# Six turns of the cached attention written out on every engine in place of a loop of three rounds of two turns

## The chip, the cores and the metric

The kernel runs on one core of one Trainium2 chip. The core has five engines that run streams of instructions of their own: TensorE (PE in the profile, with its weight loads as PEld), VectorE (DVE), ScalarE (ACT), GpSimd (POOL) and SyncE (SP), which here issues most of the transfers. They meet only at semaphores. Measured is the device time of one execution in microseconds, as the median of several runs.

## The reference

The model is one block over 32 sequences of 64 rows of 512 floats. It has an attention with a cache of earlier keys and values (8 query heads, 4 key heads, a window of 256), a causal attention over the 64 rows of each sequence, a matrix chosen per sequence among 16 experts, and a routed layer over the 8 best rows of each sequence. All is in 32-bit floats. Cut to what matters here:

```python
# cached attention, per sequence: q, k, v from x, normed and turned by position
k_all = k_blocks[block_tables]; v_all = v_blocks[block_tables]
scores = einsum('bghtd,bgsd->bghts', qg, k_all) / 16          # allowed: 256 last positions
o = einsum('bghts,bgsd->bghtd', softmax(scores), v_all) @ Wo
# causal attention over the sequence's own rows, 16 heads of 32
x1 = x + (softmax(mask(q @ k.T / sqrt(32))) @ v) @ Wo + bo    # q, k, v from o
# expert and routed layer
xe = x1 @ W[id[b]] + b[id[b]]
out = x1 + ffn_on_top_8_rows(xe)
```

## The kernel before

The 32 sequences are handled as 16 pairs, a pair being 128 rows, one per partition. A *turn* takes two pairs (PT = 2), so there are TURNS = 8 turns. Ahead of the turns stand a stage that projects queries, keys and values of all pairs, and one that multiplies weights together (up to about 213 us of the trace). Behind them stands the routed layer (from about 740 us).

In a turn d three things are interleaved on every engine, in an order written by hand in five functions `turn`, one per engine:

- the causal attention, expert and outputs of turn d (key_columns L683, query_columns L692, self_scores L702, values L711, turn_self_probs L718, weigh_self_values L726, turn_outputs L733, project_outputs L739, turn_rows_of_x L745, expert L754 on TensorE);
- most of the cached attention of turn d + 1, in eight steps `attend(d + 1, m)` (scores L645, transposed probabilities L667, weighted values L656 on TensorE; masking with a row minimum L1454, reciprocal L1461 and scaling L1464 on VectorE; exponential L1104 and copies on ScalarE);
- the first steps of turn d + 2: keys transposed (L633), its first scores, its gathers (L1717 on GpSimd) and its queries. The argument `ahead` says whether turns d + 1 and d + 2 exist (2, 1 or 0).

The step that the text speaks of most lies in the middle of a turn. VectorE sums the rows of the causal probabilities (L1542) and inverts the sums (L1544), for both pairs, and then masks the two scores of `attend(d + 1, 4)` at L1454. TensorE, having turned the probabilities (L718), cannot write the next scores (L645) into the same banks before both maskings are done.

Every wait is for a semaphore that has reached a count. `Signal.at(turn, n)` gives the count as turn times a step plus a number. Turns 0 to 5 stand in a loop of three rounds of two turns on each engine (L531 SyncE, L856 TensorE, L1212 ScalarE, L1587 VectorE, L1806 GpSimd), in which the turn's number is `i * 2 + u` with `i` in a register: the count of each wait, and the place of each slice that depends on the turn, is then worked out by register operations when the engine gets there, and a conditional jump leads back. Turns 6 and 7 are written out behind the loop with constants, turn 6 with `ahead` 1.

Of the kernel before, what the change touches and what calls it, by code (L numbers as in the profile page):

```python
# [39 lines left out]
TURNS = PAIRS // PT  # L40
# [48 lines left out]
def block_kernel(nc, a, out):  # L89

    ctx = ExitStack()
    with ctx:
# [328 lines left out]
        def _(sp):  # L421
# [87 lines left out]
            def store_turn(i):  # L509
                for j in range(PT):  # L510
                    sp.wait_ge(hid.sem, hid.at(i, j + 1))
                    sp.dma_start(xh_rows[bass.ds((i * PT + j) * P, P), :], xh[:, j]).then_inc(xh_stored[j], 16)
                    sp.wait_ge(out_add.sem, out_add.at(i, j + 1))
                    sp.dma_start(out[bass.ds(i * PT + j, 1)].rearrange("a p n -> p (a n)"), xr[:, j]).then_inc(out_stored[j], 16)
# [5 lines left out]
            def turn(d, ahead):  # L520
                if ahead >= 1:
                    load_queries(d + 1, 1)
                load_rows(d)
                if ahead >= 1:
                    sp.wait_ge(fresh[1], d * 80 + 160)
                    sp.sem_inc(s_passed, 1)
                load_experts(d)
                if ahead >= 2:
                    load_queries(d + 2, 0)

            with sp.Fori(0, (TURNS - 2) // 2) as i:  # L531
                for u in range(2):
                    turn(i * 2 + u, 2)
                    store_turn(i * 2 + u)
# [37 lines left out]
        def _(pe):  # L572
# [75 lines left out]
            def weigh_values(t, m):  # L648

                j, b = m // 4, m // 2 % 2  # L650
                pe.wait_ge(p_cop.sem, p_cop.at(t, 2 * m + 2))
                pe.wait_ge(o_cop.sem, o_cop.at(t, m))
                for c, tile in ((0, 0), (1, 1), (2, 4)) if b == 0 else ((1, 2), (2, 3), (0, 4)):
                    for g2 in range(2):
                        g = 2 * (m % 2) + g2
                        mm = pe.matmul(bank[4][64 * g2:64 * g2 + 64, 3 * P:4 * P], kv[:, j, tile, CG * CHD + g * CHD:CG * CHD + (g + 1) * CHD],  # L656
                                       pc_t[:, (2 * m + g2) % 4, c * P:(c + 1) * P], start=(tile in (0, 2)), stop=(tile == 4))
                mm.then_inc(pv_done.sem, 1)
# [194 lines left out]
            turn_keys(1, 0, (2, 3), (0, 1, 2))  # L853
            scores(1, 0)
            weigh_values(0, PAIRS_T - 1)
            with pe.Fori(0, (TURNS - 2) // 2) as i:  # L856
                for u in range(2):
                    turn(i * 2 + u, u, 2)
            turn(TURNS - 2, 0, 1)
# [141 lines left out]
        def _(act):  # L1001
# [110 lines left out]
            def copy_outputs(t, u, m):  # L1112
                n = m // 2
                act.wait_ge(pv_done.sem, pv_done.at(t, m + 1))
                nc.scalar.copy(o_t[u][:, 2 * (m % 2):2 * (m % 2) + 2, n * T:(n + 1) * T],
                               bank[4][:, 3 * P:4 * P].rearrange("p (c t) -> p c t", c=2)).then_inc(o_cop.sem, 1)
# [92 lines left out]
            exp_scores(1, 0)  # L1209
            exp_scores(1, 1)  # L1210
            copy_outputs(0, 0, PAIRS_T - 1)
            with act.Fori(0, (TURNS - 2) // 2) as i:  # L1212
                for u in range(2):
                    turn(i * 2 + u, u, 2)
            turn(TURNS - 2, 0, 1)
# [61 lines left out]
        def _(dve):  # L1277
# [188 lines left out]
            def attend(t, m):  # L1466

                for s in (2 * m, 2 * m + 1):
                    mask_scores(t, s)
                for s in (2 * m, 2 * m + 1):  # L1470
                    divide_probs(t, s)
# [112 lines left out]
            attend(0, 6)  # L1584
            attend(0, 7)
            attend(1, 0)
            with dve.Fori(0, (TURNS - 2) // 2) as i:  # L1587
                for u in range(2):
                    turn(i * 2 + u, 2)
            turn(TURNS - 2, 1)  # L1590
# [122 lines left out]
        def _(pool):  # L1713
# [46 lines left out]
            def first_masks(i):  # L1760
                nc.gpsimd.tensor_copy(turn_seen, first_seen[:, bass.ds(i * BT, BT)]).then_inc(seen_set.sem, 1)
                pool.wait_ge(seen_set.sem, seen_set.at(i, 1))
                make_mask(i, 0)
                make_mask(i, 1)
# [11 lines left out]
            def turn(d, ahead):  # L1776
                if ahead >= 1:
                    gather_cached(d + 1, 1)
                    gather_fresh(d + 1, 1)
                    make_mask(d + 1, 2)  # L1780
                add_output_bias(d)
                if ahead >= 1:
                    make_mask(d + 1, 3)
                if ahead >= 2:
                    gather_cached(d + 2, 0)
                    gather_fresh(d + 2, 0)
                    first_masks(d + 2)
                add_outputs(d)
# [14 lines left out]
            gather_cached(1, 0)  # L1803
            gather_fresh(1, 0)
            first_masks(1)
            with pool.Fori(0, (TURNS - 2) // 2) as i:  # L1806
                for u in range(2):
                    turn(i * 2 + u, 2)
            turn(TURNS - 2, 1)
# [113 lines left out]
```

## Time and profile before

| | before |
|---|---|
| median of 3 runs | 980.65 us (980.32 to 981.8) |
| the profiled execution | 977.1 us |
| its span, first to last instruction | 975.3 us |
| TensorE busy | 907.2 us, 93% |
| VectorE busy | 559.2 us, 57% |
| ScalarE busy | 393.5 us, 40% |
| GpSimd busy | 307.5 us, 32% |
| turns 0 to 5 (the loop) | 213.88 to 623.32 us |
| turn 6, turn 7 | from 623.32, from 688.48 us |
| mean granted clock of TensorE | 0.980 of full speed |

Register, jump and semaphore instructions do not count as busy. An idle time stands in brackets behind a row, with what ended it. "issue" there means that the profile shows nothing for which the engine waited. Instructions themselves are moved to the core by transfers, which the profile counts in queues of the kind "instruction": q8 holds those of TensorE (16 KB each), q14 those of the other engines.

### The profile page before, as it was taken

To read this page: it belongs to the slowest core of one execution; us is meant where nothing else is said; L and a number is where in the kernel's file an instruction comes from. 1 tells how busy PE (TensorE), PEld (TensorE's weight loads), DVE (VectorE), ACT (ScalarE), POOL (GpSimd) and SP (SyncE) were. 2 spreads that over 40 slices of the span, in tenths; PEclk is the share of its full clock that TensorE was granted. 3 is DMA by queue.
4 is the path that set the end of the run, shared out by engine and by line. 5 is a ranking of instruction groups with operands and counts; after the bars stand their busy time and mean duration, and the time that the engine had idled before them with its cause. 6 is when DMAs were issued, how large, how long until landed. Compare 5 with 4: busy or idle time off the path is not lost.

```text
span 975.3 us, 16803 instructions
## 1 busy us (share of the span) xinstructions
PE 907.2 (93%) x5242; PEld 558.7 (57%) x5242; DVE 559.2 (57%) x1372; ACT 393.5 (40%) x1424; POOL 307.5 (32%) x325
## 2 busy tenths in 40 slices
PE   6799998979999999999999999999984998999996
PEld 2344444557666666676476576666651445748862
DVE  5597851426738648458458377385463674606950
ACT  2678873434534534544435345344221014702100
POOL 6400046274354543562563564540203000000000
PEclk9899999979999999999999999999997999999998
DMA  6655342037236246246256264360764542023320
GB/s 203 186 183 171 143 162 79 12 104 229 68 122 218 74 147 212 56 155 210 80 171 191 88 220 119 137 214 1 239 258 162 203 145 105 1 87 143 120 83 22
DMA packets 48548, 134.64 MB, mean 138 GB/s; under 512 B 16011, under 2 KB 16107, under 8 KB 41058
## 3 DMA queue, kind: packets, MB, share of 16 engines
q1 hardware_dynamic: 30848, 97.62, 29.0%
q0 software_dynamic: 12576, 23.64, 8.5%
q10 hardware_dynamic: 5042, 12.33, 3.7%
q8 instruction: 47, 0.77, 0.3%
q14 instruction: 35, 0.29, 0.1%
HBM read 128.75 MB, written 21.55 MB: 154 GB/s over the span
## 4 chain that ended last, share of the span: by engine, by line
PE 72%; DVE 7%; issue 3%; ACT 2%; DMA 1%; POOL 0%; DVEq 0%; ACTq 0%; POOLq 0%
PE bank L683 6%; PE bank L754 6%; PE bank L974 6%; PE bank L909 6%; PE bank L692 6%; PE bank L739 6%; PE bank L711 5%; PE bank L656 4%; PE bank L667 4%; PE bank L645 4%; PE bank L619 4%; PE bank L960 3%; PE bank L996 3%; PE bank L702 3%; DVE arena L1542 2%
## 5 line engine op out<-in xcount | busy, mean ns | idle before, releaser
L585 PE MATMUL bank<-arena 128*128 128x512 f32 x256 | 116.5, 607 | 14.4 <-DMA arena<-in_w_qkv 8.3
L1104 ACT ACTIVATE arena<-arena 128x320 f32<-128x320 f32 x128 | 71.1, 560 | 111.3 <-DVE arena L1454 110.6
L1717 POOL DMA_INDIRECT arena<-kv_new,arena x80 | 80.5, 1006 | 35.0 <-issue 22.7
L585 PEld LDWEIGHTS bank<-arena 128*128 128x128 f32 x256 | 48.4, 195 | 72.3 <-issue 62.8
L1454 DVE CUSTOM_DVE_ANT_0 arena<-bank,arena 128x320 f32<-128x320 f32 x128 | 58.3, 489 | 45.9 <-PE bank L645 28.8
L1717 POOL DMA_INDIRECT arena<-in_cache,arena x64 | 65.8, 1028 | 29.5 <-issue 16.0
L1110 ACT COPY arena<-bank 128x384 f32<-128x384 f32 x128 | 60.0, 482 | 35.3 <-PE bank L667 35.0
L1823 POOL DMA_INDIRECT out<-arena x2 | 2.0, 1011 | 215.8 <-DVE arena L1708 215.8
L1774 POOL TENSOR_TENSOR arena<-arena 128x512 f32<-128x512 f32 x16 | 25.4, 1585 | 127.5 <-DVE arena L1513 127.5
L1756 POOL TENSOR_SCALAR arena<-arena 128x320 f32<-128x320 f32 x32 | 45.1, 1409 | 64.5 <-DVE arena L1454 61.0
L1464 DVE TENSOR_SCALAR arena<-arena 128x320 f32<-128x320 f32 x128 | 62.0, 485 | 4.5
L683 PE MATMUL bank<-arena 128*128 128x256 f32 x256 | 60.7, 394 | 3.5 <-issue 2.7
L645 PE MATMUL bank<-arena 64*128 64x320 f32 x256 | 52.4, 486 | 8.4 <-DVE arena L1454 7.5
L683 PEld LDWEIGHTS bank<-arena 128*128 128x128 f32 x256 | 49.5, 197 | 17.6 <-issue 10.5
L754 PE MATMUL bank<-arena 128*64 128x512 f32 x256 | 58.3, 598 | 0.4 <-ACT arena L1182 0.4
L711 PE MATMUL bank<-arena 128*64 128x256 f32 x512 | 58.5, 381 | 0.0
L656 PE MATMUL bank<-arena 128*64 128x128 f32 x768 | 56.9, 283 | 1.6 <-ACT arena L1110 1.6
L656 PEld LDWEIGHTS bank<-arena 128*64 128x64 f32 x768 | 41.4, 137 | 28.8 <-issue 26.5
L739 PE MATMUL bank<-arena 128*128 128x512 f32 x128 | 57.6, 593 | 0.1
L974 PE MATMUL bank<-arena 128*128 128x256 f32 (+1 forms) x288 | 56.2, 356 | 1.4 <-ACT arena L1228 1.4
L667 PE MATMUL bank<-arena 128*128 128x128 f32 x384 | 55.7, 281 | 1.9 <-DVE arena L1464 1.9
L909 PE MATMUL bank<-arena 128*128 128x512 f32 x128 | 57.1, 601 | 0.0
(191 smaller groups left out, 1660.5 us busy)
## 6 DMA issues: line engine op xcount, KB each, us to landing
arena<-in_w_exp SPq DMA_DIRECT2D x32, 1024.0 KB, 8.6
xh_rows<-arena SPq DMA_DIRECT2D x16, 512.0 KB, 2.7
arena<-in_f_qkv SPq DMA_DIRECT2D x8, 1024.0 KB, 9.6
arena<-in_w_main ACTq DMA_DIRECT2D x10, 512.0 KB
arena<-in_x_t ACTq DMA_DIRECT2D x16, 256.0 KB, 2.8
kv_new<-arena SPq DMA_DIRECT2D x16, 256.0 KB, 2.1
q_turned<-arena SPq DMA_DIRECT2D x16, 256.0 KB, 2.3
arena<-q_turned SPq DMA_DIRECT2D x16, 256.0 KB, 3.5
```

Source lines behind the costliest of these rows:

```text
L585: mm = pe.matmul(bank[2 * u + part][:], x_in[:, u, k, :], w_qkv[:, k, 512 * part:512 * part + 512], start=(k == 0), stop=(k == KD - 1))
L645: pe.matmul(bank[6 + g2][:, 0:SPAN], q_blk[rows, j, 2 * b + g, :], k_t[rows, j, g, b * SPAN:(b + 1) * SPAN], start=True, stop=True).then_i ...
L656: mm = pe.matmul(bank[4][64 * g2:64 * g2 + 64, 3 * P:4 * P], kv[:, j, tile, CG * CHD + g * CHD:CG * CHD + (g + 1) * CHD], pc_t[:, (2 * m + ...
L667: mm = pe.transpose(bank[4 + s % 2][:, c * P:(c + 1) * P], pc[:, s % 8, c * P:(c + 1) * P], ident)
L683: mm = pe.matmul(bank[m // 2][:, (m % 2) * TT:(m % 2 + 1) * TT], w_a_k[:, k, m * P:(m + 1) * P], o_t[u][:, k, :], start=(k == 0), stop=(k ...
L711: mm = pe.matmul(bank[2 + j][64 * r:64 * r + 64, 256 * b:256 * b + 256], o_t[u][:, k, n * T:(n + 1) * T], w_a_v[:, k, 256 * r:256 * r + 25 ...
L739: mm = pe.matmul(bank[j][:], oa_t[u][:, j, k, :], w_a_o[:, k, :], start=(k == 0), stop=(k == KD - 1))
L754: mm = pe.matmul(bank[2 + j][64 * b:64 * b + 64, :], x_t[:, j, k, b * T:(b + 1) * T], w_exp[:, 2 * j + b, k, :], start=(k == 0), stop=(k = ...
L909: mm = pe.matmul(bank[4 + use % 4][:], fh_t[:, k, n * P:(n + 1) * P], ring[:, c % RING, k, :], start=(k == 0), stop=(k == KD - 1))
L974: mm = pe.matmul(bank[(3, 4, 5, 0)[f % 4]][:, w * S + cols.start:w * S + cols.stop], ring[:, (c + w) % RING, k, (f % 4) * P:(f % 4 + 1) * ...
L1104: nc.scalar.activation(cols, cols, ACT.Exp, bias=neg_c[:, s % 4:s % 4 + 1], scale=-1.0, accum_out=sum_c[:, s % 4:s % 4 + 1]).then_inc(expe ...
L1717: return pool.indirect_dma_start(out=dst, out_offset=None, in_=table, in_offset=bass.IndirectOffsetOnAxis(ap=idx, axis=0), bounds_check=to ...
```

## The change

In each of the five loops the hardware loop is replaced by a loop of the program that writes the kernel. The turns' code is so written out six times, with the turn's number a constant. The functions `turn` stay as they are, and the diff is the whole of it:

```diff
@@ -528,7 +528,7 @@
-            with sp.Fori(0, (TURNS - 2) // 2) as i:
+            for i in range((TURNS - 2) // 2):
                 for u in range(2):
                     turn(i * 2 + u, 2)
                     store_turn(i * 2 + u)
@@ -853,7 +853,7 @@
-            with pe.Fori(0, (TURNS - 2) // 2) as i:
+            for i in range((TURNS - 2) // 2):
                 for u in range(2):
                     turn(i * 2 + u, u, 2)
@@ -1209,7 +1209,7 @@
-            with act.Fori(0, (TURNS - 2) // 2) as i:
+            for i in range((TURNS - 2) // 2):
@@ -1584,7 +1584,7 @@
-            with dve.Fori(0, (TURNS - 2) // 2) as i:
+            for i in range((TURNS - 2) // 2):
@@ -1803,7 +1803,7 @@
-            with pool.Fori(0, (TURNS - 2) // 2) as i:
+            for i in range((TURNS - 2) // 2):
```

On TensorE, where one turn ends and the next begins after the second turn of a round, the order before was this (ISA stands for several register operations in one instruction; waits are not shown):

```order
L656 MATMUL bank<-arena 64x128 x6
L640 ISA
L641 REGISTER_ALU
L642 REGISTER_ALU
L645 MATMUL bank<-arena 128x320 x2
L754 MATMUL bank<-arena 64x512 x8
L856 REGISTER_ALU
L856 COMPARE_AND_BRANCH
```

The jump leads back to L680 and L683. Written out, the same place reads:

```order
L656 MATMUL bank<-arena 64x128 x6
L645 MATMUL bank<-arena 128x320 x2
L754 MATMUL bank<-arena 64x512 x8
L683 MATMUL bank<-arena 128x256 x16
L645 MATMUL bank<-arena 128x320 x2
L667 MATMUL bank<-arena 128x128 x6
```

The register operations, the comparison and the jump are gone, and the matmuls stand in the order in which they ran before.

On VectorE, in the middle of a turn (from the sums of the causal probabilities to the scaling of the cached ones), the order before was this; L1454 shows a masking and the reading of its row minimum:

```order
L1542 TENSOR_REDUCE arena<-arena 128x16
L1544 RECIPROCAL arena<-arena 128x16
L1448 REGISTER_ALU
L1450 REGISTER_ALU
L1454 ISA arena<-bank,arena 128x320
L1454 ISA arena 128x1
L1448 REGISTER_ALU
L1454 ISA arena<-bank,arena 128x320
L1454 ISA arena 128x1
L1460 REGISTER_ALU
L1461 RECIPROCAL arena<-arena 128x1
```

And this is what stands there now:

```order
L1542 TENSOR_REDUCE arena<-arena 128x16
L1544 RECIPROCAL arena<-arena 128x16
L1454 ISA arena<-bank,arena 128x320
L1454 ISA arena 128x1
L1454 ISA arena<-bank,arena 128x320
L1454 ISA arena 128x1
L1461 RECIPROCAL arena<-arena 128x1
```

Four register operations have gone from between the reciprocals and nothing has changed places. TensorE's stream grows from 1892 to 3004 rows of the order's count, VectorE's from 1036 to 1351.

## Rows read from the trace of the kernel before

**Rows 1.** The page, busy us (share of the span) and number of instructions.

```profile
PE 907.2 (93%) x5242; PEld 558.7 (57%) x5242; DVE 559.2 (57%) x1372; ACT 393.5 (40%) x1424; POOL 307.5 (32%) x325
```

**Rows 2.** The page, the chain that ended last, by engine.

```profile
PE 72%; DVE 7%; issue 3%; ACT 2%; DMA 1%; POOL 0%; DVEq 0%; ACTq 0%; POOLq 0%
```

**Rows 3.** Waits of TensorE, 213.88 to 623.32 us: total us, times, longest.

```profile
PE bank L645 <- DVE arena L1454: 6.6, 6, 1.3
PE bank L683 <- issue: 2.7, 4, 1.1
```

**Rows 4.** Turns 0 to 6 as windows: length, busy us (instructions), clock, DMA share, GB/s.

```profile
core 0: us, PE busy (x) PEld busy (x) DVE busy (x) ACT busy (x) POOL busy (x), PEclk, DMA share, GB/s
213.88:283.47 69.59, 68.69 (x501) 45.47 (x501) 38.92 (x100) 29.81 (x80) 31.83 (x34) 0.96 0.39 122
283.47:351.60 68.13, 66.22 (x502) 43.66 (x501) 42.86 (x104) 29.70 (x80) 33.99 (x37) 1.00 0.45 148
351.60:419.30 67.70, 66.40 (x500) 43.56 (x500) 41.85 (x103) 29.69 (x80) 34.13 (x37) 1.00 0.47 149
419.30:487.85 68.55, 66.22 (x502) 43.65 (x501) 43.72 (x105) 29.70 (x80) 34.26 (x38) 1.00 0.46 147
487.85:555.91 68.06, 66.39 (x500) 43.55 (x500) 40.83 (x102) 29.70 (x80) 33.86 (x37) 1.00 0.46 148
555.91:623.32 67.41, 66.16 (x503) 43.66 (x501) 42.13 (x103) 29.69 (x80) 33.98 (x37) 1.00 0.46 149
623.32:688.48 65.16, 63.92 (x488) 42.39 (x486) 40.02 (x95) 27.04 (x73) 20.23 (x20) 1.00 0.38 129
```

**Rows 5.** Chain in order of time at both jumps: start us, us, what.

```profile
350.96 0.64 issue
351.60 2.43 PE bank L683 x10
354.03 0.23 issue
...
486.77 1.08 issue
...
490.28 0.78 issue
```

**Rows 6.** Instruction queue, 348 to 364, then 416 to 432: packets, MB, share.

```profile
q8 instruction: 3, 0.05, 1.1%
...
q8 instruction: 1, 0.02, 0.4%
```

**Rows 7.** TensorE in order of time, the wait before L645, turns 4, 5, 6.

```profile
526.63 0.81 PE L645 MATMUL bank<-arena 64*128 64x320 f32 x4 [0.89 <-DVE arena L1454]
...
594.02 0.81 PE L645 MATMUL bank<-arena 64*128 64x320 f32 x4 [1.25 <-DVE arena L1454]
...
661.00 0.81 PE L645 MATMUL bank<-arena 64*128 64x320 f32 x4 [0.83 <-DVE arena L1454]
```

**Rows 8.** VectorE in order of time, the two maskings, turns 4, 5, 6.

```profile
525.66 0.49 DVE L1454 CUSTOM_DVE_ANT_0 arena<-bank,arena 128x320 f32<-128x320 f32 x1 [0.19 <-issue]
...
526.08 0.49 DVE L1454 CUSTOM_DVE_ANT_0 arena<-bank,arena 128x320 f32<-128x320 f32 x1
...
592.70 0.49 DVE L1454 CUSTOM_DVE_ANT_0 arena<-bank,arena 128x320 f32<-128x320 f32 x1 [0.19 <-issue]
...
593.46 0.49 DVE L1454 CUSTOM_DVE_ANT_0 arena<-bank,arena 128x320 f32<-128x320 f32 x1 [0.27 <-issue]
...
659.94 0.49 DVE L1454 CUSTOM_DVE_ANT_0 arena<-bank,arena 128x320 f32<-128x320 f32 x1
...
660.36 0.49 DVE L1454 CUSTOM_DVE_ANT_0 arena<-bank,arena 128x320 f32<-128x320 f32 x1
```

**Rows 9.** Instruction queue, 593.8 to 595.2: packets, MB, share.

```profile
q14 instruction: 1, 0.01, 1.4%
```

**Rows 10.** Instruction queues, 213.88 to 623.32, then TensorE's, 556 to 623.

```profile
q8 instruction: 31, 0.51, 0.5%
q14 instruction: 18, 0.15, 0.1%
...
q8 instruction: 4, 0.07, 0.4%
```

## The prediction

> **What bounds the kernel now.** I read the page's busy shares first, then the chain that ended last, then the idle time of TensorE turn by turn. The reader should see three things. TensorE is busy 907.2 us, 93% of the span [rows 1]. The chain that ended last is 72% TensorE, and 3% of it is "issue", time in which an engine waits for nothing that the profile shows [rows 2]. And in the six turns of the loop, 213.88 to 623.32 us, TensorE waits in two ways: 6.6 us before L645 for VectorE's masking at L1454 (once a turn, six times) and 2.7 us before L683 for nothing ("issue", four times) [rows 3]; a third, shorter one stands once before the first L683, for ScalarE, and is not touched. All else in these turns is matmul after matmul. So a turn's length is its matmuls plus those waits, and what the change is worth must be read in the first two.
>
> The turns are laid side by side in [rows 4]: 69.59, 68.13, 67.70, 68.55, 68.06, 67.41 us for turns 0 to 5, which are the loop's, and 65.16 for turn 6, which stands written out behind the loop already. Turn 6 is the sample of what the change makes of the others: the same code, with constants in its waits, less the part that prepares the turn after next. Turn 5 is the sample of a loop turn with no jump back at either end. Turn 0 has its own reason to be long: its granted clock is 0.96 in the mean, and TensorE had stood waiting for gathers shortly before it. The change touches nothing of that.
>
> **The change part by part.** All waits, their order and all tiles stay. What goes is (a) two jumps back per engine (three rounds need two), (b) the register arithmetic that turns the round's number into the values of waits and the places of transfers, and (c) the places at which blocks of code end, which move. What comes is more code, run once each.
>
> (a) The jumps, TensorE. Where turn 1 ends and turn 2 begins, L754 runs to 350.96, TensorE idles 0.64 us, runs ten matmuls of L683 and idles another 0.23 us; at the second jump the two are 1.08 and 0.78 [rows 5]. Sum 2.73, which is the 2.7 of [rows 3]. At turns 3 and 5, where no jump is, L683 follows L754 without a gap. The lengths of the turns say a little more, since the matmuls beside the gaps are slowed too. Turn 1 is 68.13 - 67.41 = 0.72 too long and turn 3 is 68.55 - 67.41 = 1.14. Turns 2 and 4 have a shorter wait before L645 than odd turns (point b), so undisturbed they would take 67.41 - 0.36 = 67.05; they come out 0.65 and 1.01 over it. Sum: 0.72 + 0.65 + 1.14 + 1.01 = 3.52 us. That these are code transfers is seen in the instruction queue: three transfers of TensorE's code (q8) in the 16 us from 348, around the first jump, one in the 16 us from 416, around the start of turn 3 [rows 6]. They go with the jump. What is late next? Nothing on TensorE's own path: the waits for transfers of rows, queries and weights do not occur in [rows 3] at all, and 0.5 us a turn of earliness does not bring them in. The jumps of the other four engines lie in TensorE's long run of L683 and L692 (14 us) and cost nothing now; they bring nothing.
>
> The Trainium skill (Runtime: NRT & Kernel Launch, Instruction fetch mechanics) says that a taken branch to a page of code that is not held forces a transfer before execution goes on, and that crossing into the next page in a straight run is mostly hidden; for TensorE the trace agrees with both. Its Control Flow Timing section (Advanced Engine Details and Errata) has about 108 ns for a compare-and-branch. By that figure alone two jumps would be worth 0.2 us and not 3.5, and the whole sum about 1.7 us, 979.0; the idle of 0.64 and 1.08 decides against it.
>
> (b) The wait before L645. It is 1.25 us in turn 5, 0.89 in turn 4, and 0.83 in turn 6 [rows 7]. Odd turns like 5 and even ones like 4 would make 3 x 1.25 + 3 x 0.89 = 6.4 in the loop, against 6.6 in [rows 3]. What ends it is VectorE's second masking of a pair (L1454), behind two reductions (L1542) and reciprocals (L1544). In turns 4 and 5 VectorE idles 0.19 us for "issue" before the first masking, and in turn 6 the row shows no idle time there; the second masking starts 0.42 us after the first in turns 4 and 6 but 0.76 after it in turn 5, 0.27 of that idle for "issue" [rows 8]. Two causes, then. First, register arithmetic, of which the order shows two operations in a row between reciprocal and first masking: 0.19 us at most in every loop turn. Of this 0.89 - 0.83 = 0.06 us reaches TensorE, which I take. Second, a pause of 0.35 us in the odd turns alone, at the same instruction each round. One transfer of the other engines' code (q14) starts between 593.8 and 595.2, right behind the pause that ends at 593.46 [rows 9]: VectorE's code passes from one block to the next there. It is worth 1.25 - 0.89 = 0.36 us in turns 1, 3 and 5. Written out, the turns no longer lie at the same places in the blocks. The four engines together had 18 such transfers of 0.15 MB in the six turns, some 8 KB each and three a turn [rows 10]; about one a turn is VectorE's, I estimate, which has most of the instructions. The exposed stretch is about 7 of VectorE's 143 instructions of a turn (counted in its order, waits among them), one in twenty. Six turns with a chance of 1 in 20 at 0.36 us cost 0.1 us.
> So (b) brings 3 x 0.36 = 1.08 from the block end and 6 x 0.06 = 0.36 from the registers, 1.44 us, less 0.1.
>
> Register operations elsewhere cost nothing: TensorE's busy time in turns 1 to 5 is 66.2 to 66.4 us whatever the round, and turn 6 differs only by the matmuls it lacks [rows 4]; on ScalarE, GpSimd and SyncE the work waits for TensorE and not the reverse. If that cover were gone, the most is 0.19 us per exposed chain.
>
> (c) More code. The straight part of TensorE's code is fetched in 31 transfers over the six turns, some four of them, I estimate, owed to the jumps, so about 27 will remain; turn 5 has four of them in 67 us and no idle time from them [rows 10]. Cost nothing, with the bound in the rivals. Behind the loop, block ends of VectorE and ScalarE fall elsewhere in a tail where short chains lie open (picking the rows, the softmax of the second attention). One hit costs 0.36 us, one lost gains as much; I take 0.1 as a loss and keep 0.4 either way. The register settings ahead of the loops go as well; below 0.3 us.
>
> **The sum.** Check by lengths: a turn without jump, registers and block end is 67.41 - (1.25 - 0.83) = 66.99. Turn 0 becomes 69.59 - 0.07 = 69.52, turns 1 to 5 are 5 x 66.99 = 334.95, together 404.47. They take 623.32 - 213.88 = 409.44 now. Gain 4.97 us, the same as 3.52 + 1.44. Less 0.2 for new block ends: 4.8. The profiled execution took 977.1 us, so 972.3 there. The runs' median is 980.65, 3.5 above the profiled one, and I take the gain off it unchanged: 975.9 us.
>
> **The rivals.**
> 1. Only the jumps go: the pause at a block end is met again in about half of the turns, or what turn 6 shows before L645 is owed to the missing preparation of a later turn. For it: turn 6 lacks that part. Against it: the part stands behind the wait in the turn's order. Gain 3.5, time 977.1.
> 2. The change does not do what it says: the idle time at the jumps is not code but a hand-over of buffers at a turn's start, and stays. Against it: the start of turns 3 and 5 has the same waits and no gap. Only some of (b) is left, 980.0.
> 3. A straight run of 27 code transfers is not hidden. Each must then be fetched while 1 MB expert weights are loading, and TensorE's sequencer stands at the block's end. At the idle of the first jump, 0.64 us, this is 27 x 0.64 = 17.3, less 4.8: 993.1, slower. It decides from 4.8/27 = 0.18 us a transfer upward. Against it: turns 5 and 6 fetch in just this way beside the same loads, with no gap.
> 4. Another stretch at the lower clock, as in turn 0: 69.59 - 67.05 = 2.5 us back, 978.4. In the trace the lower level follows only on long waits, and the change makes none.
>
> **How the numbers follow.** Forecast 0.71, rival 1 0.12, rival 2 0.09, rival 3 0.03, rival 4 0.05. About 0.2% (2 us) is what a measurement can tell from no change. Faster by more than that: nearly all of the forecast and of rival 1, half of rival 4, 0.85. Within: rival 2 and the edges, 0.12. Slower: rival 3, 0.03. The range is 973.6 to 978.8: below, the full 4.97 with both tail terms and a run's spread (the three runs span 1.5 us); above, rivals 1 and 4.
>
> **What would show it.** Right: no "issue" wait before L683 in the waits of turns 1 to 5; each of these turns 67.0 us long; the wait before L645 0.83 in most, sum near 5.0; fewer q8 transfers in these turns, about 27 for 31; turn 6 still 65.2. A wait of 1.2 before L645 somewhere means a block end there. Wrong: idle before any L683 although no jump is left, gaps in the midst of L692 or L711 (rival 3), a granted clock under 1.00 in turns 1 to 5 (rival 4), or a gain in the turns that the tail gives back.

## The result, and the profile after

The kernel with the turns written out takes 973.86 us (median of 4 runs, 972.93 to 975.32) against 981.22 us for the kernel before (4 runs, 980.32 to 981.85). The ratio of the runs is 0.9927, with a 95% interval of 0.9910 to 0.9944: faster by 0.7%, or 7.4 us, with 5.5 to 8.8 us as the interval. Its profiled execution took 973.17 us with a span of 971.4 us, against 977.1 and 975.3. A later comparison of the same two kernels gave 974.04 against 979.92 us, ratio 0.9940 (0.9921 to 0.9959).

First the page of the changed kernel (busy us, share, number of instructions; then TensorE's and the others' instruction queues: packets, MB, share):

```profile
PE 908.8 (94%) x5242; PEld 560.9 (58%) x5242; DVE 557.6 (57%) x1372; ACT 393.1 (40%) x1424; POOL 306.3 (32%) x325
...
q8 instruction: 41, 0.67, 0.3%
q14 instruction: 35, 0.29, 0.1%
```

As many instructions ran as in [rows 1], with the same busy times within 2 us. The span is what shrank. Next the waits of TensorE in the six turns, now 213.47 to 618.06 us (us in total, times, longest):

```profile
PE bank L645 <- DVE arena L1454: 5.0, 6, 0.8
PE bank L683 <- ACT arena L1115: 0.6, 1, 0.6
```

Against [rows 3], the 2.7 us of "issue" before L683 are gone, and the wait before L645 fell from 6.6 to 5.0, six times 0.83. And the turns as windows, with the columns of [rows 4]:

```profile
213.47:283.22 69.75, 68.92 (x500) 45.65 (x500) 38.74 (x100) 29.69 (x80) 31.82 (x34) 0.96 0.39 122
283.22:350.19 66.97, 66.14 (x502) 43.67 (x501) 42.11 (x103) 29.59 (x80) 33.99 (x37) 1.00 0.47 150
350.19:417.16 66.97, 66.14 (x503) 43.68 (x501) 42.07 (x103) 29.59 (x80) 33.86 (x37) 1.00 0.47 150
417.16:484.12 66.96, 66.13 (x502) 43.66 (x500) 42.11 (x103) 29.59 (x80) 34.04 (x37) 1.00 0.45 150
484.12:551.09 66.97, 66.14 (x502) 43.68 (x501) 41.43 (x103) 29.69 (x80) 33.95 (x37) 1.00 0.46 150
551.09:618.06 66.97, 66.14 (x503) 43.67 (x501) 42.08 (x103) 29.59 (x80) 33.87 (x37) 1.00 0.47 150
618.06:683.23 65.17, 63.93 (x488) 42.42 (x486) 40.11 (x95) 27.02 (x73) 20.21 (x20) 1.00 0.38 129
```

Turns 1 to 5, of five different lengths in [rows 4], now all take 66.97 us. Turns 0 to 5 take 404.59 us where they took 409.44. Turn 6 is unchanged.

**What the tail did.** By the start of turn 7 the trace is 688.48 - 683.23 = 5.25 us ahead, 0.4 of it from the stage before the turns. At the end it is 3.9 us ahead. So 1.35 us were given back, most of it in one place of turn 7. The chain in order of time (start us, us, what), first of the changed kernel, then of the kernel before:

```profile
713.38 0.70 DVE arena L1549
714.09 0.14 issue
714.22 3.57 PE bank L726 x64
```

```profile
718.63 0.70 DVE arena L1549
719.33 0.14 issue
719.47 1.17 PE bank L726 x32
...
720.68 0.40 issue
721.08 0.70 DVE arena L1555
```

The 64 matmuls of L726 take 3.57 us where before VectorE could start 1.61 us after them (719.47 to 721.08). Windows around the place give the granted clock in the third number from the right (0.83 after, 1.00 before):

```profile
712.00:722.00 10.00, 7.51 (x79) 5.72 (x80) 3.99 (x6) 1.39 (x3) 0.00 (x0) 0.83 0.69 267
```

```profile
717.00:727.00 10.00, 7.17 (x81) 4.63 (x82) 4.24 (x8) 1.64 (x3) 0.00 (x0) 1.00 0.71 274
```

TensorE came back from its wait for L1549 at the lower level (1.2 GHz) in this execution, and at the upper in the first trace of before, after the same wait of 2.63 us. The next traces say whether that belongs to the change.

### The profile page after: what moved, and what is told of

Same layout as the page of the kernel before. It is cut to its first block, busy times and chain, and to the rows that moved or that the text cites. A ratio compares the mean times of both kernels' runs of the same rounds, so it can differ in the third digit from the quotient of the medians.

```text
span 971.4 us, 15858 instructions
## 1 busy us (share of the span) xinstructions
PE 908.8 (94%) x5242; PEld 560.9 (58%) x5242; DVE 557.6 (57%) x1372; ACT 393.1 (40%) x1424; POOL 306.3 (32%) x325
## 4 chain that ended last, share of the span: by engine, by line
PE 74%; DVE 6%; issue 2%; ACT 2%; DMA 1%; POOL 1%; DVEq 0%; POOLq 0%; ACTq 0%
PE bank L683 6%; PE bank L711 6%; PE bank L754 6%; PE bank L909 6%; PE bank L974 6%; PE bank L692 6%; PE bank L739 6%; PE bank L656 4%; PE bank L667 4%; PE bank L645 4%; PE bank L619 4%; PE bank L702 3%; PE bank L960 3%; PE bank L996 3%; DVE arena L1542 2%
## 5 line engine op out<-in xcount | busy, mean ns | idle before, releaser
L1454 DVE CUSTOM_DVE_ANT_0 arena<-bank,arena 128x320 f32<-128x320 f32 x128 | 57.6, 489 | 41.8 <-PE bank L645 28.7
L1464 DVE TENSOR_SCALAR arena<-arena 128x320 f32<-128x320 f32 x128 | 59.8, 467 | 4.5
L683 PE MATMUL bank<-arena 128*128 128x256 f32 x256 | 60.4, 395 | 0.6 <-ACT arena L1115 0.6
L645 PE MATMUL bank<-arena 64*128 64x320 f32 x256 | 52.4, 485 | 6.8 <-DVE arena L1454 5.8
L754 PE MATMUL bank<-arena 128*64 128x512 f32 x256 | 58.3, 598 | 0.4 <-ACT arena L1182 0.4
L711 PE MATMUL bank<-arena 128*64 128x256 f32 x512 | 58.5, 381 | 0.0
L683 PEld LDWEIGHTS bank<-arena 128*128 128x128 f32 x256 | 49.8, 197 | 14.1 <-issue 5.7
```

Of the source, the lines that this page charges most:

```text
L645: pe.matmul(bank[6 + g2][:, 0:SPAN], q_blk[rows, j, 2 * b + g, :], k_t[rows, j, g, b * SPAN:(b + 1) * SPAN], start=True, stop=True).then_i ...
L683: mm = pe.matmul(bank[m // 2][:, (m % 2) * TT:(m % 2 + 1) * TT], w_a_k[:, k, m * P:(m + 1) * P], o_t[u][:, k, :], start=(k == 0), stop=(k ...
L711: mm = pe.matmul(bank[2 + j][64 * r:64 * r + 64, 256 * b:256 * b + 256], o_t[u][:, k, n * T:(n + 1) * T], w_a_v[:, k, 256 * r:256 * r + 25 ...
L754: mm = pe.matmul(bank[2 + j][64 * b:64 * b + 64, :], x_t[:, j, k, b * T:(b + 1) * T], w_exp[:, 2 * j + b, k, :], start=(k == 0), stop=(k = ...
```

## The experiments

Lengths from the traces, in us. "Turns 1 to 6" runs from the first L683 of turn 1 to that of turn 7; it leaves out turn 0, whose length moves with its stretch at the lower clock, between 68.6 and 69.8. Turn 7 is counted up to the first matmul of the routed layer (L866). Each ratio compares timed runs with those of the kernel before that were made beside them; the kernels moved by 2 and by 4 have one run each and no ratio.

| kernel | turn 0 | turns 1 to 6 | turn 7 | ratio to before, 95% |
|---|---|---|---|---|
| before, first trace | 69.59 | 405.02 | 52.97 | |
| before again | 69.53 | 405.22 | 53.78 | 0.9993 (0.9975 to 1.0010) |
| TensorE alone written out | 69.55 | 401.92 | 54.04 | 0.9963 (0.9949 to 0.9976) |
| VectorE alone | 68.63 | 404.77 | 53.92 | 1.0006 (0.9990 to 1.0021) |
| all but TensorE | 69.52 | 407.04 | 53.98 | 0.9998 (0.9982 to 1.0014) |
| one round of six turns | 69.55 | 400.52 | 54.92 | 0.9934 (0.9917 to 0.9951) |
| before, VectorE's code moved by 16 | 69.56 | 404.49 | 52.63 | 1.0015 (1.0001 to 1.0029) |
| changed, first trace | 69.76 | 400.01 | 54.10 | 0.9927 (0.9910 to 0.9944) |
| changed again | 69.72 | 400.13 | 54.03 | 0.9940 (0.9921 to 0.9959) |
| changed, moved by 10 | 68.59 | 400.01 | 52.62 | 0.9939 (0.9919 to 0.9960) |
| changed, moved by 2 | 69.44 | 400.29 | 53.81 | |
| changed, moved by 4 | 68.74 | 400.28 | 52.62 | |
| changed, wait split | 69.38 | 399.56 | 54.16 | 0.9957 (0.9943 to 0.9972) |

### 1. The kernel before, again

No edit.

> The kernel before, unchanged. Its profiled execution took 977.1 us while its timed runs took 980.3 to 981.9; the changed kernel's profiled execution (973.2) agrees with its timed runs. Theory A (the stalls at the loop's jumps differ from execution to execution, and the first trace caught a cheap one): the new trace shows the two jumps at TensorE dearer than 2.7 us of idle, some 4 to 7 us, and is 2 to 4 us longer. Theory B (the jumps cost the same each time, the runs differ elsewhere): 2.7 us of idle before L683 again, and a difference, if there is one, ahead of 213 us or behind 683 us.

Measured: 980.81 us, the kernel itself. The waits of TensorE in its six turns:

```profile
PE bank L645 <- DVE arena L1454: 6.4, 6, 1.3
PE bank L683 <- issue: 3.1, 4, 1.1
```

3.1 us before L683, so the jumps cost about the same as in the first trace, and theory A falls. But the span is 980.3 us and not 975.3, and the difference lies outside the six turns. The first L683 comes at 216.94 instead of 213.88. Part of it, 1.4 us, is the stretch behind 160 us, here with its granted clock (0.93; in the first trace the like stretch has 1.00). Ahead of it the trace is 1.6 us late, behind it 3.0:

```profile
160.00:183.00 23.00, 20.05 (x85) 10.42 (x83) 7.10 (x26) 10.52 (x26) 8.33 (x9) 0.93 0.02 5
```

```profile
160.00:180.00 20.00, 17.37 (x76) 8.46 (x76) 7.11 (x26) 9.74 (x25) 7.02 (x8) 1.00 0.02 5
```

Turn 7 is 53.78 long here, with the unchanged kernel. Over all traces it is 52.6 to 53.0 in four (two of the loop form, two written out) and 53.8 to 54.9 in the others (both forms). In the ten microseconds around L726 the granted clock is 1.00 in those four, 0.83 in eight others, and 0.66 in the one of 54.92 us (experiment 6). So the 1.1 us that the changed kernel "gave back" in turn 7 is a matter of the execution and not of the change, as are some 3 us ahead of the turns.

### 2. TensorE alone

```diff
-            with pe.Fori(0, (TURNS - 2) // 2) as i:
+            for i in range((TURNS - 2) // 2):
```

> Only TensorE's six turns are written out; the other four engines keep the loop. If TensorE's jump is the cost (my account): the 2.7 us of idle before L683 are gone, turns 1 to 5 alternate between 67.4 (odd) and 67.05 (even), gain 3.5 us in the trace, and more in timed runs if theory A holds (5 to 6). If the jumps of the other engines hold TensorE up (rival): L683 still waits at turns 2 and 4, gain under 1.5 us.

Measured: 977.86 us, 0.37% faster (0.24 to 0.51), which is 3.2 us under the 981.1 of the kernel before and not the 5 to 6 of theory A. There is no idle before L683; the turns' windows:

```profile
286.42:353.92 67.50, 66.14 (x502) 43.67 (x500) 42.13 (x103) 29.67 (x80) 33.93 (x37) 1.00 0.46 149
353.92:421.06 67.14, 66.15 (x502) 43.69 (x500) 42.48 (x103) 29.66 (x80) 34.07 (x37) 1.00 0.46 150
```

The alternation of odd and even turns is as expected, but each is some 0.09 us longer than my 67.41 and 67.05, and turns 1 to 6 gained 3.09 us, not 3.5. Something in TensorE's written-out code costs 0.09 us a turn (experiment 11). The jumps themselves are then worth 3.09 + 5 x 0.09 = 3.5. That the other engines' jumps hold TensorE up is refuted: they are all still there.

The jump can also be read directly. One line of the kernel before, L856 on TensorE's sequencer (duration in ns: least, median, most, of three executions), and under it the jump of the small loop of the first stage, L605, with six:

```profile
L856 PEldq COMPARE_BRANCH  x3: 83/3912/4353, 347.4 to 619.8; - x3
...
L605 PEldq COMPARE_BRANCH  x6: 76/212/239, 33.9 to 116.3; - x6
```

Not taken, the jump takes 0.08 us. Taken, it takes 0.2 us in the small loop and 3.9 and 4.4 us in the large one, and transfers of its code run meanwhile [rows 6]. The sequencer takes the jump while matmuls of L754 still run: the first begins at 347.42, 3.54 us before the last of them ends at 350.96. The next L683 starts 0.27 us after the jump's end. So the first idle time is the jump less 3.27: 3.91 - 3.27 = 0.64 and 4.35 - 3.27 = 1.08. This holds in all ten taken jumps of the five kernels whose TensorE has the loop. In all but one of them a second idle time follows within L683.

### 3. VectorE alone, and 4. all but TensorE

```diff
-            with dve.Fori(0, (TURNS - 2) // 2) as i:
+            for i in range((TURNS - 2) // 2):
```

(and the same for SyncE, ScalarE and GpSimd in the second kernel)

> Only VectorE's six turns are written out. My account: the wait before L645 is 0.83 us in every turn that has no jump before it and no more than that elsewhere, the 2.7 us before L683 stay, gain 1.4 us. Rival (the 1.25 us was no matter of VectorE's code): the wait stays 1.25 in odd turns, gain 0.

> All but TensorE written out. My account: like the run with VectorE alone (ScalarE, GpSimd and SyncE bring nothing), gain 1.4 us within 0.3 in the trace; the L683 idle stays. Rival: the other engines' jumps matter too, gain clearly above that run's.

Measured: 980.65 and 980.67 us, no gain in either. Waits of TensorE in the six turns, VectorE alone, then all but TensorE:

```profile
PE bank L683 <- issue: 4.5, 4, 1.4
PE bank L645 <- DVE arena L1454: 4.4, 6, 0.7
```

```profile
PE bank L683 <- issue: 5.4, 3, 2.0
PE bank L645 <- DVE arena L1454: 4.4, 6, 0.7
```

The wait before L645 fell as my account had it, and further: from 6.6 to 4.4 us, 0.73 a turn, below even the 5.0 of the full change. So the rival of the run with VectorE alone had the gain about right (0.25 us in the trace, none in the times) and its reason wrong. What came instead was a dearer jump. The L683 idle rose from 2.7 to 4.5 and 5.4 us. The chain at the first jump of the fourth kernel (start us, us, what), and the jump itself:

```profile
350.75 2.02 issue
352.77 1.64 PE bank L683 x3
...
L856 PEldq COMPARE_BRANCH  x3: 83/5193/5292, 347.2 to 622.2; - x3
```

5.2 and 5.3 us instead of 3.9 and 4.4, and 4.5 and 4.7 with VectorE alone. So both expectations missed the sum (1.4 us expected, 0.25 found in the one, 2.0 us lost in the other), and the missing term is named: the jump's price is not a constant. The matmuls queued ahead of it cover 3.27 us in these kernels too, so the jump itself took longer. TensorE's instruction queue between 348 and 353 us (packets, MB, share), first of the kernel before, then of the fourth kernel:

```profile
q8 instruction: 2, 0.03, 2.3%
```

```profile
q8 instruction: 2, 0.03, 5.0%
```

Two transfers of 16 KB took 0.9 us each before, one after the other, and 2.0 us each in the fourth kernel, where they ran side by side. Slower transfers of code are thus part of the dearer jump there. Why they met, and why the jump rose with VectorE alone, is open. In the fourth kernel TensorE then also ran a stretch at the lower clock behind the idle of 2.02 us (granted clock 0.98 in turn 2), which did not follow on the 1.92 us at the second jump.

### 5. The changed kernel, again

No edit.

> The changed kernel, unchanged, in more runs. Theory C (what the trace shows is all: 4.9 us less in turns 0 to 6, about 1 us given back in turn 7 by a stretch at the lower clock; the 7.4 us of the first comparison came from a few runs that all began with an early first stage): turns 1 to 5 again 66.97 us each, median some 4 to 5 us under the kernel before, 976 to 977.5. Theory D (timed runs gain more than the profiled pair): 973.5 to 974.5 again, 7 us under.

Measured: 974.04 us (972.67 to 977.08), 0.60% faster (0.41 to 0.79). Turns 1, 2, 3 and 5 are 66.97 again and turn 4 is 67.10. The median is nearer to theory D's numbers, but the interval of 4.0 to 7.7 us holds the trace's 5 us. The runs of before in this comparison lie between 977.25 and 982.15 us, those of the changed kernel between 972.67 and 977.08: the lowest are 4.6 apart. Since the places that vary (experiment 1) shift single executions by 1 to 3 us, medians of few runs do not settle the last microsecond. The kernels of experiments 6 and 8, with almost the same turns, ran beside the same runs of before and came out 5.8 and 5.2 us under them. That the change gains about 5 us in the turns is shown. Whether timed runs gain one more stays open.

### 6. One round of six turns

```diff
-            with pe.Fori(0, (TURNS - 2) // 2) as i:
-                for u in range(2):
-                    turn(i * 2 + u, u, 2)
+            with pe.Fori(0, 1) as i:
+                for u in range(TURNS - 2):
+                    turn(i * 6 + u, u % 2, 2)
```

(the same on all five engines)

> On every engine one round of six turns: the turn's number is still worked out in registers, but no jump back is taken. It separates jumps from registers. My account: no idle before L683, wait before L645 0.89 us (1.25 where a block end of VectorE's code meets it, by the count in turn 1 alone), turns 1 to 5 67.0 to 67.1 (one of 67.4), six turns together 0.4 to 0.8 us above the changed kernel and 4.2 to 4.5 under the one before. Rival (register operations carry the gain): idle gone but turns 67.4 and longer, gain at most 3.5.

Measured: 974.12 us, 0.66% faster; no idle before L683; wait before L645 0.84 in every turn. It did not separate what it was meant to: with one round the number is known when the program is built, and the order shows a single register operation left on VectorE. It is therefore the changed kernel with a jump that is not taken, and it confirms that such a jump costs nothing (0.07 us on the sequencer, no idle time). So no experiment parts the register operations from the loop. It showed something else. Turn 4 took 67.41 us, for this reason (waits of TensorE in that turn):

```profile
PE bank L645 <- DVE arena L1454: 0.8, 1, 0.8
PE bank L633 <- DMA arena<-kv_new,arena: 0.2, 1, 0.2
```

The keys of turn 6 are transposed (L633) as soon as their gathers have landed, and in turn 4 the last gather here lands just when TensorE comes for it. In the first trace of before it had landed 1.05 us ahead of that L633, in the first trace of the changed kernel 0.82 us. The idle is 0.2 us of the 0.43 by which the turn is longer; in the rest TensorE is busy, 66.37 us where the other turns have 66.15.

### 7. The kernel before with VectorE's code moved

```diff
+            for _ in range(16):
+                dve.sem_inc(s_passed, 1)
             with dve.Fori(0, (TURNS - 2) // 2) as i:
```

> The kernel before with 16 idle semaphore increments on VectorE ahead of its loop, which only move its code against the block ends (they run while VectorE waits). If the pause in odd turns is a block end (my account): it leaves the second masking, the wait before L645 is about 0.9 us in odd turns too, odd turns are 0.36 shorter as far as the next jump doesn't take it. If it belongs to the odd turn itself (other counts in its waits, the other half of the buffers): 1.25 in turns 1, 3 and 5 as before.

Measured: 981.21 us, no faster (by the ratio 0.01 to 0.29% slower). Its waits in the six turns:

```profile
PE bank L645 <- DVE arena L1454: 5.4, 6, 0.9
PE bank L683 <- issue: 3.4, 4, 1.2
```

Sixteen idle instructions took the pause out of all odd turns: 6 x 0.9 = 5.4, where three were 1.25. The counts in the waits and the halves of the buffers are what they were, so those explanations fall. The pause goes by the place of VectorE's code, and with the code transfer right behind it [rows 9] the end of a block is what is left. But only 0.53 us of the 1.1 arrived in turns 1 to 6. The idle at the jumps rose by 0.7 us and took the rest, as in experiments 3 and 4.

### 8, 9 and 10. The changed kernel with VectorE's code moved

```diff
             attend(1, 0)
+            for _ in range(10):        # then 2, then 4
+                dve.sem_inc(s_passed, 1)
             for i in range((TURNS - 2) // 2):
```

> The changed kernel with 10 idle semaphore increments on VectorE ahead of the turns. By my count of its code (143 instructions a turn, blocks of 128) this moves a block end onto the second masking of turn 5 and of no other. My account: wait before L645 1.2 us and turn length 67.3 in turn 5 alone, the others 0.83 and 66.97. Rival (block ends cost VectorE nothing; the pause was the loop's): 0.83 everywhere.

> The run with 10 idle increments missed: its wait before L645 was 0.83 us in every turn, and VectorE's one visible pause of 0.35 us stood in turn 6. Counted from that pause back by 128 instructions, the block end in turn 5 lies 9 or 10 instructions before the second masking there, so 2 idle increments instead of 10 put it on that masking. If block ends act in straight code too: wait before L645 some 1.2 us in turn 5, that turn 67.3 us, the others as they were. If they act only behind a jump: 0.83 everywhere.

> As the run with 2 increments, 2 instructions further, to bracket the place since the trace misses a few of VectorE's rows. One of the two should show the longer wait in turn 5 if block ends act in straight code; neither if they don't.

Measured with 10: 0.83 us before L645 everywhere. My count of instructions had been off by nine or so. That the kernel with constants has fewer register settings at its start may be why; this is not shown. With 2 and with 4 the longer wait stands in turn 5 and in no other: 1.10 us, and turn 5 is 67.24 and 67.25 us long. VectorE and TensorE in order of time, turn 5 of the kernel moved by 2:

```profile
590.03 0.49 DVE L1454 CUSTOM_DVE_ANT_0 arena<-bank,arena 128x320 f32<-128x320 f32 x1
...
590.71 0.49 DVE L1454 CUSTOM_DVE_ANT_0 arena<-bank,arena 128x320 f32<-128x320 f32 x1 [0.18 <-issue]
...
591.36 0.81 PE L645 MATMUL bank<-arena 64*128 64x320 f32 x4 [1.10 <-DVE arena L1454]
```

The second masking starts 0.68 us after the first instead of 0.42. So the pause comes in straight code as well, at 0.27 us where it falls on an open place. Two instructions that do nothing put it there, and with ten it is gone from there.

### 11. The wait split in two

```diff
                 pe.wait_ge(q_loaded[j], t * 16 + 16)
                 pe.wait_ge(keys_cop.sem, keys_cop.at(t, 3 * (j + 1)))
+                pe.sem_inc(s_passed, 1)
                 pe.wait_ge(masked.sem, masked.at(t, 2 * m))
```

> The changed kernel, with the waits for keys and queries before TensorE's scores taken by an instruction of its own (an increment nobody waits for), so that the first L645 matmul waits for the masking alone, as it does in the loop form. In all traces so far that matmul starts 0.06 us after the masking's end in the loop form and 0.15 where TensorE's code has constants. If the number of waits on the matmul is the cause: 0.06, wait before L645 0.74 us, turns 1 to 5 66.88, together 0.6 us less over seven turns, too little to be told in the times. If it is the constant as such: 0.15 and 66.97 as before.

Measured: turn 5 of the changed kernel, then of this one (one line lower in its source). Each time the second masking and the matmul that waits for it:

```profile
588.13 0.49 DVE L1454 CUSTOM_DVE_ANT_0 arena<-bank,arena 128x320 f32<-128x320 f32 x1
...
588.77 0.81 PE L645 MATMUL bank<-arena 64*128 64x320 f32 x4 [0.83 <-DVE arena L1454]
```

```profile
589.63 0.49 DVE L1455 CUSTOM_DVE_ANT_0 arena<-bank,arena 128x320 f32<-128x320 f32 x1
...
590.18 0.81 PE L646 MATMUL bank<-arena 64*128 64x320 f32 x4 [0.74 <-DVE arena L1455]
```

From the masking's end to the matmul 0.15 us became 0.06, in all seven turns, and turns 1 to 6 take 399.56 us instead of 400.01. The trace also says where the 0.09 us were. There are three waits ahead of L645: for keys, for queries, and for the masking, which comes last. TensorE's sequencer at L642, the line of the wait for the masking, first in the kernel before, then in the changed one:

```profile
L642 PEldq ALU_OP  x36: 32/32/36, 219.8 to 618.7; - x36
...
L642 PEldq EVENT_SEMAPHORE  x64: 51/51/2688, 159.8 to 663.0; - x64
```

With constants, the wait for the masking stands on a semaphore instruction of its own on the sequencer. In turn 5 of the changed kernel this starts at 588.66, after the masking's end at 588.62, and takes 0.05 us, and only then come the weight load of L645 (588.74) and the matmul (588.77). In the loop form, and in this experiment, the other waits are taken by an instruction ahead, and that for the masking stands on the weight load itself. So my expectation was right in the number, and "the number of waits on the matmul" is more exactly an instruction between the wait and the matmul. The gain of 0.45 us is shown in the trace and is far below what the times can tell (975.57 us, within the spread of the changed kernel).

## Why the prediction was right, and where a step missed

The forecast of 975.9 us lies 2.0 above the measured 973.86, inside its range of 973.6 to 978.8, and the sign and the cause are as forecast. The size fits less well than the time. The forecast gain of 4.8 us lies between 3.9 in the two profiled executions (972.3 forecast, 973.17 measured) and 7.4 in the medians, whose interval of 5.5 to 8.8 us does not hold it; that of the second comparison, 4.0 to 7.7 us, does. The time came in 0.26 us above the lower edge of the range, so that it lies inside is in part luck. What is borne out closely is the gain in the turns.

**The turns.** 66.99 forecast for turns 1 to 5, 66.97 measured; 404.47 for turns 0 to 5, 404.59 measured (turn 0 alone 0.24 over its 69.52). Taking turn 6 as the sample of a written-out turn carried this, better than any of the terms by themselves.

**(a) The jumps**, 3.52 us: about right, 3.5 by TensorE alone. The working took the wait before L645 as 0.89 us in every even turn, and in turn 2 it was 1.07:

```profile
390.00 0.81 PE L645 MATMUL bank<-arena 64*128 64x320 f32 x4 [1.07 <-DVE arena L1454]
```

That is the difference between the prediction's 6.4 and the 6.6 of [rows 3]. So 0.18 of the 3.52 us belonged to (b) in that trace; the sum is the same. In the trace of experiment 1, where turn 2 waits 0.89, the same reckoning gives 3.7 for the jumps. The 27 code transfers forecast for six turns were 25. That the part is worth the same whatever else is changed was tacitly assumed, and this was wrong: with the other engines written out and TensorE not, the idle at the jumps was twice as much, 5.4 us. The two terms, 3.52 and 1.44, add up only together; apart they gave 3.09 and, at best, 0.25.

**(b) The wait before L645**, 1.25 and 0.89 to 0.83: right in size and cause. The term for the registers, 0.06 a turn, was right as a sum and wrong in its working. Writing VectorE out takes 0.90 - 0.73 = 0.17 us a turn off the wait (experiments 7 and 3). This is near the bound of 0.19, the idle time ahead of the first masking, where the loop form has its two register operations. And 0.09 came back by the semaphore instruction ahead of L645 (experiment 11), which the prediction had not seen although turn 6 held it.

**(c) Block ends** at a new place: the changed kernel hit none, 0.83 in all six turns, and missed one by two instructions, which was luck. Where one was put on the masking in straight code it cost 0.27 us, not 0.36.

**What is late next.** "Nothing" was too much said. In turn 4 a gather cost 0.4 us in one trace and seemingly 0.1 in another (67.41, 67.10). In the first trace of before it had landed 1.05 us early.

**The rivals.** Rival 1 (only the jumps) is refuted by the wait of 0.83. Rival 2 is refuted by experiment 2, rival 3 by turns without a gap in L692 or L711. Rival 4 did not come in turns 1 to 5, whose granted clock stayed at 1.00. A stretch at the lower clock came in turn 7, at 1.1 us, but by the execution and not by the change: the unchanged kernel shows it too.

**The tail and the level.** The tail's allowance of 0.4 us either way was too small, since turn 7 alone varies by 1.1 in most traces. And the level was taken from three runs, without knowing that single executions differ by 3 us ahead of the turns. That may explain the 2.0 us between forecast and time; no run shows it.

## What to carry to other kernels

On an engine that is hardly ever idle, compare like pieces of the trace by length. A repetition that stands outside the loop is a measurement of the change before it is made. The taken jump of a loop of long code, whose target has to be fetched, cost 3.9 to 5.3 us here and not the 0.2 us of a small loop. Matmuls queued before it covered 3.27 us of each. Judge a part of such a change only together with the rest: the half that removes waits in front of a jump can be eaten by the jump.

## What the runs showed of the hardware

- A taken jump of TensorE: 0.21 to 0.24 us in a loop of 24 matmuls, 3.9 to 5.3 us in a loop of two turns; not taken 0.08 us. The Trainium skill (Advanced Engine Details and Errata, Control Flow Timing) has about 108 ns for a compare-and-branch, which stands between the two cheap ones here. The Trainium skill (Runtime: NRT & Kernel Launch, Instruction fetch mechanics) says that a taken branch to a page of code that is not held must wait for a transfer of that page. The trace agrees: transfers of TensorE's code run during each dear jump.
- VectorE paused at certain places of its code, which moved when instructions were put ahead of it, and a code transfer stood right behind the one looked at. The pause made the wait before L645 longer by 0.36 us in the loop and by 0.27 us in straight code.
- The first matmul of L645 started 0.15 us after the masking's end where a semaphore instruction of the sequencer took the wait, and 0.06 us after it where its own weight load did.
- After the same wait of 2.63 us in turn 7, TensorE came back at the upper level in four traces and at the lower in nine, of either form of the kernel. It is worth some 1.1 us here, and 2.3 in the one trace with the longer stretch.
